# One pass over all columns for the FFN input; POOL copies the tile and the old keys; ScalarE's two copies change places

**Trace summary.** The page is one execution under the profiler, slowest core; times in us unless marked ns, Lnnn a source line. Parts: engine busy times, 40 slices in busy tenths (PEclk is TensorE's granted clock), DMA queues, the critical chain, the costliest instruction groups (busy, mean ns, idle before and its releaser), DMA issues.

```text
span 869.5 us, 13631 instructions
## 1 busy us (share of the span) xinstructions
PE 618.4 (71%) x3257; PEld 316.3 (36%) x3257; DVE 816.6 (94%) x1163; ACT 790.0 (91%) x1868; POOL 185.5 (21%) x242
## 2 busy tenths in 40 slices
PE   5679999999976666667666576666667666675764
PEld 4668877877853221212112121211212122121211
DVE  6769998998987999999999999999999999999996
ACT  3777877877877999999999999999999999999997
POOL 4425445445431211010101101011010101101010
PEclk9989999999995555555555555555555555555555
DMA  6000022041524100000000000000000000000000
GB/s 176 2 1 13 17 49 43 14 64 27 57 38 86 24 1 21 12 9 21 0 21 0 21 12 9 21 0 21 9 12 12 9 21 0 21 12 9 21 0 6
DMA packets 58996, 19.84 MB, mean 23 GB/s; under 512 B 48988, under 2 KB 58593, under 8 KB 58849
## 3 DMA queue, kind: packets, MB, share of 16 engines
q1 hardware_dynamic: 58976, 19.62, 11.1%
HBM read 13.84 MB, written 5.77 MB: 23 GB/s over the span
## 4 chain that ended last, share of the span: by engine, by line
ACT 44%; issue 30%; PE 12%; DVE 10%; SPq 1%; POOL 1%; DMA 1%; ACTq 1%; DVEq 0%; POOLq 0%
ACT ps L582 29%; ACT sp L564 9%; DVE lnm L860 6%; PE ps L1215 2%; PE ps L1193 2%; PE ps L1175 2%; PE ps L1163 2%; ACT xkT L673 2%; ACT pTs L479 1%; PE ps L1208 1%; DVE yTs L732 1%; PE ps L1144 1%; ACT vs L479 1%; DVE st L704 1%; ACT parts L646 1%
## 5 line engine op out<-in xcount | busy, mean ns | idle before, releaser
L860 DVE TENSOR_REDUCE lnm<-ps 128x1024 f32 (+1 forms) x512 | 586.8, 1212 | 6.0 <-PE ps L1215 5.2
L582 ACT ACTIVATE ps<-ps,lnm 128x1024 f32<-128x1024 f32 x512 | 557.7, 1092 | 5.7 <-DVE lnm L860 1.9
L1215 PE MATMUL ps<-kst,qst 48*128 48x512 bf16 x1024 | 303.2, 602 | 175.2 <-ACT ps L582 170.0
L1215 PEld LDWEIGHTS ps<-kst,qst 48*128 48x128 bf16 x1024 | 52.2, 101 | 406.1 <-ACT ps L582 376.5
L582 ACT ACTIVATION_READ_ACCUMULATOR ps<-ps,lnm (+1 forms) x512 | 102.4, 200 | 0.0
L448 POOL TENSOR_TENSOR fT<-fT,lnm 128x32 f32<-128x32 f32 x16 | 3.9, 246 | 458.3 <-ACT ps L582 458.3
L564 ACT ACTIVATE sp<-sp,z 128x128 f32<-128x128 f32 x256 | 99.0, 394 | 1.7 <-DVE z L839 1.5
L414 POOL TENSOR_TENSOR sp<-sp,z 128x512 f32<-128x512 f32 x64 | 65.3, 1041 | 120.0 <-DVE z L848 120.0
L1317 PE MATMUL ps<-xkT 128*128 128x128 f32 x128 | 39.1, 461 | 15.6 <-ACT ps L582 15.6
L564 ACT ACTIVATION_READ_ACCUMULATOR sp<-sp,z 128x1 f32 x256 | 49.6, 194 | 0.0
L350 POOL TENSOR_TENSOR fT<-fT,cst 128x16 f32<-128x16 f32 x15 | 43.6, 2908 | 1.2
(11 more groups left out here) (161 smaller groups left out, 657.9 us busy)
## 6 DMA issues: line engine op xcount, KB each, us to landing
qst<-scr_q SPq DMA_DIRECT2D x64, 96.0 KB, 2.4
scr_k<-parts SPq DMA_DIRECT2D x16, 96.0 KB, 1.9
scr_q<-parts SPq DMA_DIRECT2D x16, 96.0 KB, 2.0
kst<-scr_k SPq DMA_DIRECT2D x3, 384.0 KB
xs<-in_L_attn_x SPq DMA_DIRECT2D x4, 256.0 KB, 3.3
biasm<-in_alibi SPq DMA_DIRECT2D x1, 1024.0 KB, 5.4
scr_q<-parts SPq DMA_DIRECT2D x16, 64.0 KB, 1.8
out<-x SPq DMA_DIRECT2D x16, 64.0 KB, 1.6
```

The source lines that it names most:

```text
L582: act.activation(bank(b, 2), bank(b, 2), ACT.Exp, bias=col(lnm), accum_out=col(lz)).then_inc(l_slots, 1)
L860: dve.tensor_reduce(lnm[:, bass.ds(t, 1), i:i + 1].rearrange("p a b -> p (a b)"), bank(b, 2), AX.X, ALU.max, negate=True).then_inc(l_max, 1)
L1215: last = pe.matmul(ps[:, b + n, :], qst[rows, h, :], kst[rows, c, h, :], start=True, stop=True)
```

**Timings so far.**

| what | value |
| --- | --- |
| time, median of 3 runs | 870.5 us (870.34 to 870.8) |
| time of the profiled execution | 871.28 us |
| its span | 869.5 us |
| busy over the span: PE, DVE, ACT, POOL | 71%, 94%, 91%, 21% |
| busy from 119 to 145 us (26 us, two tiles): PE, DVE, ACT, POOL | 24.88, 23.66, 20.68, 12.44 us |
| granted TensorE clock, 119 to 145 us | 1.00 |
| granted TensorE clock, 296 to 869 us | 0.50 |
| L897 DVE, old keys, in the tile at 121 us | 0.63 us |
| L808 and L811 DVE, FFN input, in the same tile | 0.27 and 0.58 us |
| L889 DVE copy of 128x1024 from PSUM, mean | 1224 ns |
| L894 DVE copy of 128x128 from PSUM, mean | 280 ns |
| L383 POOL copy of a 128x128 window, mean | 401 ns |
| POOL idle before the first normalization of a tile, steady | 6.33 us |

**Task.**

```python
# FFN of layer 0 (xn is the normalized input)
beta = jnp.mean(jnp.abs(weight))
w_q = jnp.clip(ste_round(weight / (beta + EPS)), -1.0, 1.0)
gamma = jnp.max(jnp.abs(xn))
xq = jnp.clip(xn * QB / gamma, -QB + EPS, QB - EPS)
y = jnp.einsum('bsd,du->bsu', xq, w_q) * (gamma * beta / QB)
# attention of layer 0
masked = (rel > 0) | (rel < -WINDOW)
scores = jnp.einsum('bhqd,bhkd->bhqk', q, k) * scale + bias[None]
probs = jax.nn.softmax(scores, axis=-1)
y = jnp.einsum('bhqk,bhkd->bhqd', probs, v)
...
x = x + attn @ wo.T + ffn
```

**Modification.** The two instructions on the FFN input are done once, in place, over all 2048 columns of `xfT`, in step 1 on VectorE. POOL then adds zero (`cst[:, 3:4]`) to a tile of it and so copies it into `ffx`, one step ahead of its use, between the two normalizations. POOL also copies the old block's keys for the next tile, ahead of its first normalization, where VectorE did it within the tile. ScalarE copies the transposed probabilities of the first half before the values `v` and no longer after them.

```diff
--- before.py
+++ after.py
@@ -118,7 +118,7 @@
         ks = sb("ks", [P, 2, 2, 2, P])
         vs = sb("vs", [P, 2, 2, 2 * C])
         win = sb("win", [C, 2, P])
-        ffx = sb("ffx", [C, 2, 2, P])
+        ffx = sb("ffx", [C, 2, P])
         sp = sb("sp", [P, 2, 16, P])
         z0 = sb("z0", [P, 2, 3, 16])
         pTs = sb("pTs", [P, 2, 8, P])
@@ -182,7 +182,7 @@
             sem("p1_ready"), sem("rem_ready"), sem("p2_ready"), sem("split_ready"))
         scr_w = [sem("scr_w0"), sem("scr_w1")]
         kst_in, kst_tail, scr_tail = sem("kst_in"), sem("kst_tail"), sem("scr_tail")
-        ffx_step = sem("ffx_step")
+        ffx_step, kb_ready = sem("ffx_step"), sem("kb_ready")
         gate_step, gate_pe, exp_in, exp2_in = sem("gate_step"), sem("gate_pe"), sem("exp_in"), sem("exp2_in")
         q_in = [sem("q_in0"), sem("q_in1")]
         l_scores, l_max, l_slots = sem("l_scores"), sem("l_max"), sem("l_slots")
@@ -383,6 +383,23 @@
                 pool.tensor_tensor(win[:, u, :], xnT[:, tok(t)], cst[:, 3:4].broadcast_to([P, P]),
                                    ALU.add).then_inc(win_ready, 1)
 
+            def ffn_input(t, u):
+
+                if isinstance(t, int) and t == 0:
+                    pool.wait_ge(ffx_step, 2)
+                if later(t, 1):
+                    pool.wait_ge(x1_done, t - 1)
+                pool.tensor_tensor(ffx[:, u, :], xfT[:, tok(t)], cst[:, 3:4].broadcast_to([P, P]),
+                                   ALU.add).then_inc(ffx_ready, 1)
+
+            def key_window(t, u):
+
+                pool.wait_ge(k_copied, t)
+                if later(t, 1):
+                    pool.wait_ge(scores_done, (t - 1) * 2)
+                pool.tensor_tensor(ks[:, u, :, 0, BLK:P], ks[:, 1 - u, :, 1, BLK:P],
+                                   cst[:, 3:4].unsqueeze(2).broadcast_to([P, 2, BLK]), ALU.add).then_inc(kb_ready, 1)
+
             rstd_a(0)
             rstd_b(0)
             rstd_a(1)
@@ -415,8 +432,12 @@
                                            z0[:, u, 2, hs].unsqueeze(2).broadcast_to([P, 4, P]),
                                            ALU.mult).then_inc(probs_ready, 1)
 
+                if has(t, -1) and (not isinstance(t, int) or t + 1 < T):
+                    key_window(t + 1, v)
                 if has(t):
                     normalize(0)
+                if has(t, 1):
+                    ffn_input(t - 1, v)
                 if has(t, 2):
 
                     pool.wait_ge(rem_ready, t - 1)
@@ -591,6 +612,8 @@
                 v = 1 - u
                 early(t, T, 0)
                 early(t, T + 1, 5, 6)
+                if has(t, 1):
+                    copy_pT(t - 1, 0)
                 if has(t):
                     act.wait_ge(kv_done, t + 1)
                     if later(t, 1):
@@ -609,8 +632,6 @@
                     over_rms(2)
                     over_rms(3)
                     over_rms_T(2)
-                if has(t, 1):
-                    copy_pT(t - 1, 0)
                 early(t, T, 1)
                 if has(t, 1):
 
@@ -801,15 +822,11 @@
                 dve.tensor_tensor(fsc[:, 9:10], fsc[:, 13:14], fsc[:, 10:11], ALU.mult).then_inc(fsc_ready, 1)
                 dve.wait_ge(fsc_ready, 4)
 
-            def ffn_input(t, u):
-
-                if later(t, 1):
-                    dve.wait_ge(x1_done, t - 1)
-                dve.tensor_scalar(ffx[:, u, 0, :], xfT[:, tok(t)], fsc[:, 8:9], LIM, ALU.mult,
-                                  ALU.min).then_inc(ffx_step, 1)
-                dve.wait_ge(ffx_step, t + 1)
-                dve.tensor_scalar(ffx[:, u, 1, :], ffx[:, u, 0, :], -LIM, fsc[:, 9:10], ALU.max,
-                                  ALU.mult).then_inc(ffx_ready, 1)
+            def ffn_inputs():
+
+                dve.tensor_scalar(xfT, xfT, fsc[:, 8:9], LIM, ALU.mult, ALU.min).then_inc(ffx_step, 1)
+                dve.wait_ge(ffx_step, 1)
+                dve.tensor_scalar(xfT, xfT, -LIM, fsc[:, 9:10], ALU.max, ALU.mult).then_inc(ffx_step, 1)
 
             def add_bias(t, u, h):
 
@@ -891,14 +908,7 @@
 
                     kv = ps[:, 2, 0:2 * P].rearrange("p (j n) -> p j n", j=2)
                     dve.tensor_copy(ks[:, u, :, 1, :], kv)
-                    own = dve.tensor_copy(ks[:, u, :, 0, 0:BLK], kv[:, :, 0:BLK])
-                    if later(t):
-                        dve.wait_ge(k_copied, t)
-                        dve.tensor_copy(ks[:, u, :, 0, BLK:P], ks[:, v, :, 1, BLK:P]).then_inc(k_copied, 1)
-                    else:
-                        own.then_inc(k_copied, 1)
-                if has(t, 1) and not (isinstance(t, int) and t == 1):
-                    ffn_input(t - 1, v)
+                    dve.tensor_copy(ks[:, u, :, 0, 0:BLK], kv[:, :, 0:BLK]).then_inc(k_copied, 1)
                 if has(t, 1):
                     reciprocal(t - 1, v, 1)
                 if has(t, 2):
@@ -955,7 +965,7 @@
                     dve.tensor_scalar(dmax[:], ident[:], fsc[:, 5:6], None, ALU.mult).then_inc(amax_ready, 1)
                 if isinstance(t, int) and t == 1:
                     ffn_scales()
-                    ffn_input(0, 0)
+                    ffn_inputs()
                 early(t, T, 4)
                 if has(t, 2):
 
@@ -1154,6 +1164,8 @@
 
                 pe.wait_ge(q_copied, t + 1)
                 pe.wait_ge(k_copied, t + 1)
+                if later(t):
+                    pe.wait_ge(kb_ready, t)
                 if h:
                     pe.wait_ge(v_copied, t + 1)
                 for b in range(2):
@@ -1206,7 +1218,7 @@
                     pe.wait_ge(tern_step, 6)
                 for j in range(CH):
                     pe.matmul(ps[:, 7, 0:C], yTs[:, u, j, :], woT[:, j, :], start=(j == 0), stop=False)
-                pe.matmul(ps[:, 7, 0:C], ffx[:, u, 1, :], tern[:], start=False, stop=True).then_inc(x1_done, 1)
+                pe.matmul(ps[:, 7, 0:C], ffx[:, u, :], tern[:], start=False, stop=True).then_inc(x1_done, 1)
 
             def score_half(turn, b):
                 h, c = turn
```

**After the run.** The edit cost 6.8% of the run time.

The changed kernel takes 928.99 us (median, 928.3 to 930.76) against 870.42 us for the kernel before, measured beside it: a ratio of 1.0678, 95% interval 1.0664 to 1.0693, so 58.6 us slower. The profiled execution has a span of 927.3 us.

The account below looks back on a forecast made before the run. It took the first stage's tile period to be bound by a chain through ScalarE, POOL and VectorE; +0.4 us over 13 tiles and +1.6 us for the one-time pass made +2.0 us, so 872.4 us, range 870.2 to 874.6.

Parts of the forecast that it names:

- a little more on POOL's chain: First-stage tiles: POOL's new copy before the split adds 0 to +0.05 us a tile, +0.4 us over 13 tiles.
- one long pass on VectorE: Before a reciprocal, paid once: two VectorE passes of 2048 columns, 2.5 us in all, +2.0 over tile 0's 0.52 us.
- the case on the other side: First stage: POOL's split falls from 0.73 to 0.61 us, PE gives back 0.1 us a tile; time 870.8 us.
- the list of waits: First-stage tile: VectorE waits at three points, POOL's second normalization for the reciprocal; no TensorE wait for the FFN input.
- one chain: Said to close the first-stage period of about 12.9 us: exponentials, reciprocal, POOL's normalizations, rstd, xn1, row maximum, next exponentials.
- POOL's slack: First-stage tile: 0.28 us idle before POOL's second normalization absorbs the 0.40 us copy except for 0.12 us.
- The one pass over all columns: Once on VectorE before a reciprocal: 0.5 ns an element, 1.25 us for each of two passes of 2048 columns.
- The net +1.6 us: One-time cost of the all-column limit: +2.0 us, less some 0.4 us taken back by POOL's slack there.
- The keys on POOL: First-stage tile: POOL's key copy, about 0.40 us, falls into POOL's idle 6.3 us.
- The strongest way to the other side: First stage: POOL's split shortens without VectorE's transfers beside it, PE is fed earlier; -1.3 us in all, 870.8 us.

**Why the prediction was wrong.**

The prediction said 872.4 us, slightly slower; the kernel took 928.99 us. The direction was right by luck: the reasons given for it, a little more on POOL's chain and one long pass on VectorE, were worth 2 us of 58.6. (By the time printed before, 870.5 us, the sum gives 872.5, and the case on the other side 871.2 and not 870.8; neither slip matters here.)

**The main cause** is a wait on TensorE that the prediction did not have. In each tile TensorE goes from the projections of q, k and v to the output projection of an older tile, and that begins with a wait for the FFN input. The change moved the making of this input from VectorE to POOL, behind POOL's first normalization. VectorE had it ready: before, TensorE was idle ahead of this projection for 1.9 us in the whole run, and none of it for the FFN input. POOL's first normalization needs a reciprocal that comes at the very time at which TensorE wants to start. So TensorE stood idle for 2.86 us in a steady tile (46.6 us in 15 waits), and the tile grew from 12.9 to 16.9 us. There was hardly any idle time on TensorE to take this up: before, it was busy for 24.88 of 26 us. A tile has 2.3 us more idle time on TensorE and 1.7 us slower work, which makes the 4.0 us. With the two calls of POOL exchanged, copy first and normalization second, the kernel took 868.26 us; with TensorE's wait moved behind the sixteen matmuls that do not need the input, 880.08 us.

**The clock added to it.** Behind the idle 2.86 us the granted clock was 0.71 and then 0.52 for 4.7 us, and the matmuls and transposes in that stretch took about 1.7 us more. With the wait filled with repeated matmuls, the clock stayed at 1.00 and the time was 905.12 us: 23.9 us of the loss of 58.6 us are the clock's, and the other 34.7 us come with the late input. That the clock stayed up where TensorE kept working agrees with what the Trainium skill says in "TensorE: Matmul & The Clock Gate" (Part 1): throttled is the default state of the clock, and activity of TensorE releases it.

**Step that failed: the list of waits, in which TensorE's wait for the FFN input was missing and so stood at nothing.** The prediction followed one chain, exponentials to reciprocal to POOL's two normalizations to the next exponentials, and asked of POOL's new copy only what it does to POOL's own successors (+0.12 us, and 0 to +0.05 us a tile after slack on VectorE). Measured was +4.0 us a tile. It did not follow the copy's result to its reader. Its price could be read from the trace of before: the output projection began at 118.81; POOL's first normalization of that tile began at 119.19 and took 2.0 us; with a copy of 0.4 us behind it the input is there at 121.6, 2.8 us after TensorE wants it. The text of the change called the copy one step ahead of its use; in time it is not, since POOL's step runs one normalization into TensorE's next.

**POOL's slack: right, and not what mattered.** The prediction said that POOL's 0.28 us idle ahead of the second normalization pays for all but 0.12 us of the copy of 0.40 us. In the changed kernel, with the copy between the two normalizations, they start 224.00 - 220.34 = 3.66 us apart against 3.70 before: nothing is later on that chain. With the copy ahead of the first normalization, in POOL's idle time, the starts of the two normalizations moved from 3.70 to 3.31 us apart and the tile went from 12.9 to 12.5 us. So there was a gain of 0.4 us a tile to be had from the same instructions in another order. About 0.2 us of it is there with the other half of the change alone, the keys on POOL and ScalarE's new order: that kernel had tiles of 12.7 us.

**The one pass over all columns: sized right, its consequence not.** The estimate was 1.25 us for each of the two instructions, and they took 1.29 us. The rate was taken from a copy within SBUF, and not from one out of PSUM. The net +1.6 us was too small: even with POOL's copy ahead of its first normalization, TensorE waited 2.56 us for the input once, the clock was 0.64 over the next 4 us, and the first reciprocal of the next tile came 3.5 us later than before.

**The keys on POOL and ScalarE's order cost nothing**, as the prediction said for the keys; it had no term for the order. With these two changes and without the new FFN input the kernel took 867.02 us, 3.6 us less than before (ratio 0.9957).

**The strongest way to the other side** named in the prediction was a gain of 0.1 us a tile as TensorE is fed earlier. Such a gain is there, 0.2 us a tile, in the kernel with the keys and the order alone; in the full change the new wait hides it. The range had no case of a new wait between engines, and that is why it was far too narrow.

**What to carry to other kernels.**

For each instruction that moves to another engine, write down two times from the trace of before: when its reader first wants the result, and when the new engine's program reaches it, behind all that stands ahead of it there and what that waits for. An engine's idle share (POOL 21% busy here) says nothing about the place in the order. A wait in front of a group of matmuls belongs in front of the one that needs it, and an idle stretch of TensorE is to be priced with the slower matmuls behind it: here 1.7 us behind 2.86 us.

**What the runs showed of the hardware.**

- The granted clock fell late: it was 1.00 all through the idle 2.9 us and 0.71 and 0.52 in the 4.7 us of work behind it. In stretches of half a microsecond it was still 1.00 up to 224.0, 0.69 in the next, and 0.50 from 224.5 to 227.5. An idle 0.87 us in a tile left it at 1.00, both with TensorE's wait moved behind the sixteen matmuls and with the wait filled with repeated ones.
- A VectorE `tensor_scalar` of 128x2048 fp32 within SBUF took 1.29 us, while a copy of half as many columns from PSUM took 1.22 us.
- Sixteen more matmul instructions a tile, put into TensorE's wait, made the changed kernel 23.9 us faster: the clock behind the wait was 1.00 and no longer 0.71 and 0.52.
